# Two streams of token groups: a fixed order per engine in place of strict turns

**Profile.** One profiled execution on the slowest core, in us unless ns is written; L12 is line 12 of the kernel. 1 busy time (PEld: TensorE's weight loads), 2 busy tenths in 40 slices (PEclk: granted clock), 3 DMA queues, 4 the chain that ended last, 5 costly groups with the idle time before them and its releaser, 6 DMA issues. The chain is left out here.

```text
span 1356.9 us, 14475 instructions
## 1 busy us (share of the span) xinstructions
PE 925.3 (68%) x5077; PEld 689.3 (51%) x5077; DVE 569.3 (42%) x2185; ACT 216.7 (16%) x652; POOL 215.1 (16%) x210
## 2 busy tenths in 40 slices
PE   1599999999964944931695275485598763698453
PEld 0388898998942332321364054253466722568322
DVE  5421111111135965967411343634416357316475
ACT  1111111111111011000121131132020150120250
POOL 3491000000001011010365201101110001110110
PEclk9699998999976955965698556655597675695675
DMA  4100000000000000012022100000000000000000
GB/s 191 43 2 1 0 0 0 0 0 0 0 0 0 0 17 0 1 50 91 20 32 22 36 1 0 1 1 0 1 0 0 0 1 0 16 0 0 0 0 15
DMA packets 16144, 18.51 MB, mean 14 GB/s; under 512 B 1370, under 2 KB 12794, under 8 KB 15843
## 3 DMA queue, kind: packets, MB, share of 16 engines
q1 hardware_dynamic: 12388, 15.36, 3.3%
q0 software_dynamic: 3712, 2.61, 1.6%
HBM read 13.08 MB, written 4.88 MB: 13 GB/s over the span
## 5 line engine op out<-in xcount | busy, mean ns | idle before, releaser
L482 PE MATMUL warm_bank<-warm_operand 128*128 128x256 bf16 x1792 | 239.5, 274 | 0.0
L482 PEld LDWEIGHTS warm_bank<-warm_operand 128*128 128x128 bf16 x1792 | 178.5, 110 | 16.5
L534 DVE SCALAR_TENSOR_TENSOR cell_ring<-cell_tanh 128x8 f32<-128x8 f32 x256 | 46.2, 181 | 279.9 <-ACT cell_tanh L524 279.9
L602 PE MATMUL l_bank<-full_params,l_xn 128*128 128x128 f32 x64 | 17.0, 434 | 137.5 <-DVE l_xn L570 137.5
L561 POOL TENSOR_TENSOR mid_moments<-mid_moments,full_params 128x4 f32<-128x4 f32 x24 | 23.9, 1009 | 458.0 <-DVE mid_moments L276 458.0
L478 PE MATMUL cell_bank<-cell_ring,gate_rec 128*128 128x8 f32 x512 | 95.0, 258 | 0.0
L524 ACT ACTIVATE cell_tanh<-cell_bank 128x16 f32<-128x16 f32 x256 | 47.3, 185 | 274.1 <-PE cell_bank L478 274.1
L477 PEld LDWEIGHTS cell_bank<-cell_ring,ff_rec 128*128 128x128 f32 x512 | 79.1, 193 | 8.7 <-DVE cell_ring L534 2.4
L602 PEld LDWEIGHTS l_bank<-full_params,l_xn 128*128 128x128 f32 x64 | 11.5, 217 | 141.8 <-DVE l_xn L570 104.4
L478 PEld LDWEIGHTS cell_bank<-cell_ring,gate_rec 128*128 128x128 f32 x512 | 78.7, 194 | 0.0
L477 PE MATMUL cell_bank<-cell_ring,ff_rec 128*128 128x8 f32 x512 | 75.4, 219 | 2.4 <-DVE cell_ring L542 1.4
(11 more groups left out here) (415 smaller groups left out, 1726.4 us busy)
## 6 DMA issues: line engine op xcount, KB each, us to landing
abar_rows<-in_W_dram SPq DMA_DIRECT2D x2, 2048.0 KB
full_params<-in_full_params_dram SPq DMA_DIRECT2D x1, 3299.0 KB, 14.5
spread_params<-in_spread_params_dram SPq DMA_DIRECT2D x1, 1156.0 KB, 13.9
token_rows<-routed_rows SPq DMA_DIRECT2D x4, 272.0 KB, 2.6
expert_sums<-moe_sum SPq DMA_DIRECT2D x1, 1024.0 KB, 4.5
moe_sum<-expert_sums SPq DMA_DIRECT2D x4, 256.0 KB, 3.5
out_dram<-residual SPq DMA_DIRECT2D x4, 256.0 KB, 2.3
full_params<-in_full_params_dram SPq DMA_DIRECT2D x1, 836.5 KB
```

Of the source, the lines that this page charges most:

```text
L482: nc.tensor.matmul(warm[:, 0:WARM_N], still[:, 0:P], still[:, 0:WARM_N], start=True, stop=True)
L534: v.scalar_tensor_tensor(out=ring[:, k + 1, :], in0=act_out[:, k % 2, B:2 * B], scalar=1.0, in1=act_out[:, k % 2, 0:B], op0=ALU.add, op1=A ...
L602: last = nc.tensor.transpose(bank[:, j * P:(j + 1) * P], src[:, j, :], ident)
```

**Old kernel.**

| what | value |
|---|---|
| median of 3 runs | 1363.83 us (1352.4, 1363.83, 1364.47) |
| the profiled execution's own time | 1359.01 us |
| its span, first to last instruction | 1356.9 us |
| TensorE (PE) busy in the span | 925.3 us, 68% |
| VectorE (DVE) busy | 569.3 us, 42% |
| ScalarE (ACT) busy | 216.7 us, 16% |
| GpSimd (POOL) busy | 215.1 us, 16% |
| mean granted TensorE clock | 0.756 of full speed |

**Reference program.**

```python
x = x + _layernorm(_L0_attn_ref(_layernorm(x), ...))   # here: only its output projection is in the stage
x = x + _layernorm(_L0_ffn_ref(_layernorm(x), ...))    # a real 128x128 product and a bias
x = x + _layernorm(_L1_attn_ref(_layernorm(x), ...))   # state-space layer: 16 scans along the tokens
#   probs = softmax(x @ Wr + br); the two best of 8 experts        (router, end of the first stage)
x = x + _layernorm(_L1_ffn_ref(_layernorm(x), ...))    # mixture of experts, a stage without streams
x = x + _layernorm(_L2_attn_ref(_layernorm(x), ...))   # gated linear attention, 2 heads
x = x + _layernorm(_L2_ffn_ref(_layernorm(x), ...))    # x @ W_lin.T + low-rank parts of the 2 best of 8 experts
x = x + _layernorm(_L3_attn_ref(_layernorm(x), ...))   # Mamba-2: convolution, 4 heads, gate, norm
x = x + _layernorm(_L3_ffn_ref(_layernorm(x), ...))    # per sequence: the expert of least reconstruction loss, its adapter
return x
```

**Patch.** In the three stages a table per stage and engine gives, as a string of digits, whose piece is written next: 0 for the first stream, 1 for the second. A stream's pieces for its two groups are now one sequence, so on an engine a stream can go on to its second group while the other is still in its first. Which pieces there are, their instructions, the buffers, the banks and the waits inside a stream stay.

```diff
--- before.py
+++ after.py
@@ -107,6 +107,55 @@
     running = [part(n) for n in range(STREAMS)]
     while running:
         running = [p for p in running if next(p, "over") != "over"]
+
+
+ORDER = {
+    "l0_to_router": {
+        "vector": (
+            "1011111001010101110100000011111101010101010000001111101111110101001000101010100110111100100001010101"
+            "0111111011111111111101010101000000101010101010000010000000101010100101111110000010101010101101111001"
+            "010010001010101001101111001000010101010111111011111111111000000000000000000000"),
+        "tensor": (
+            "1010110011101011111110000011111101010010000000001110001100111111111111101010110000010100100000000011"
+            "00"),
+        "scalar": (
+            "1010110011001011001100"),
+        "gpsimd": (
+            "10101010101100110101001100"),
+    },
+    "layer2": {
+        "vector": (
+            "1111011111100100000001011111110000101110001100010111110011111010000000001011110111111111111110000000"
+            "0000000000001111111111011100101101000000000001011111110000101110001100010111110011111010000000001011"
+            "11011111111111111000000000000000000011111110000000"),
+        "tensor": (
+            "10111001101111001000100011001100111001101111001000100011001100"),
+        "scalar": (
+            "1011111110110001010000010110001100101111111011000101000001011000110010"),
+        "gpsimd": (
+            "1011001100110100110010"),
+    },
+    "layer3": {
+        "vector": (
+            "0101010101010000001111110000000000001110101101000011000101100011111111001010101010010000000000000001"
+            "0101010101010101010101111010101010101011011110101010001111111111110000001011111000001111010001100001"
+            "01000101101111111101001001011001000000000000000111100101101001011111111111111010101010101011111111"),
+        "tensor": (
+            "0101001000010001000011101110111110100000010110111100110001100000010110000111101101111110100000010110"
+            "1111100111"),
+        "scalar": (
+            "0101000000111110001111001100000000001111101111110000000000111111111100110000000000111111011111"),
+        "gpsimd": (
+            "010101000111001001110001110101"),
+    },
+}
+
+
+def in_order(parts, order):
+
+    for c in order:
+        next(parts[int(c)], None)
+    assert all(next(p, "over") == "over" for p in parts)
 
 
 class Memory:
@@ -640,19 +689,22 @@
     yield from s.step(v.tensor_tensor(k[:, 5], k[:, 7], over(k[:, 0, :, 3], E), ALU.mult))
 
 
-def run_streams(nc, phase):
+def run_streams(nc, phase, stage):
 
     with ExitStack() as ctx:
         ctx.callback(nc.all_engine_barrier)
         streams = [phase(ctx, n) for n in range(STREAMS)]
         block = ctx.enter_context(nc.Block())
 
+        def all_turns(stream, name, eng):
+            for turn in range(TURNS):
+                yield from stream[name](eng, turn)
+
         def program(name):
             def _(eng):
                 for prologue in [s[name + "_first"] for s in streams if name + "_first" in s]:
                     prologue(eng)
-                for turn in range(TURNS):
-                    by_turns(lambda n: streams[n][name](eng, turn))
+                in_order([all_turns(stream, name, eng) for stream in streams], ORDER[stage][name])
             return _
 
         block.gpsimd(program("gpsimd"))
@@ -790,7 +842,7 @@
 
         return dict(gated=gated, sync=sync, gpsimd=gpsimd, scalar=scalar, tensor=tensor, vector=vector)
 
-    run_streams(nc, stream)
+    run_streams(nc, stream, "l0_to_router")
 
 
 def moe(nc, m, w1_in, b1_in, w2_in, b2_in):
@@ -1267,7 +1319,7 @@
             vector_first=vector_first,
             gpsimd=gpsimd, scalar=scalar, tensor=tensor, vector=vector)
 
-    run_streams(nc, stream)
+    run_streams(nc, stream, "layer2")
 
 
 L3_STEPS = 41
@@ -1619,7 +1671,7 @@
             vector_first=lambda dve: dve.wait_ge(sem["zeroed"], 2),
             gpsimd=gpsimd, scalar=scalar, tensor=tensor, vector=vector)
 
-    run_streams(nc, stream)
+    run_streams(nc, stream, "layer3")
 
 
 def launch(nc, ins, out):
```

**Predicted.** Dependencies of two groups in step, not an engine, bound the three stages; half of at most some 245 us, about 35, 32 and 58 us, 125 together, gives 1239 us, 8 times in 10 between 1190 and 1300.

**After the run.** The kernel now needs 10.3% less time.

The kernel took 1221.05 us (median of 4 runs, 1215.96 to 1224.49) against 1364.15 us (median of 4 runs of the kernel before): a ratio of 0.8966, with a 95% interval from 0.8908 to 0.9024. The profiled execution took 1215.96 us, its span is 1214.2 us.

A forecast was written before the change was run, and what follows sets the result against it.

The forecast's parts named there:

- a group's own chain: Three stages: one group's work with nothing overlapped, half of a turn's busy time on four engines; about 80, 72, 138 us.
- some 245: Three stages: the most us that could go, from 826 us of turns to 581 us for two groups in sequence.
- The sum: Three stages: savings of about 35, 32 and 58 us, 125 us together, giving 1239 us.
- The half: Three stages: part of some 245 us taken as gain, 125 us; latencies, shared engines and stage ends keep the rest.
- The prediction's rival: Three stages: fixed order misfits real durations, nothing gained, some 17 more ScalarE table loads add 22 us; 1386 us; slower 0.04.
- The second part: Three stages: if real durations differ from the fixed order, an engine stands before the wrong stream's piece; nothing is gained.

**Why the prediction was right.**

**What bounded the stages: right.** The prediction said that no engine bounds the three stages, but the dependencies of two groups that run in step, and that a group's own chain is the floor, which it took as 80, 72 and 138 us. With the streams run one after the other a group alone took 70.4, 68.0 and 114.8 us. Two in sequence make 141, 136 and 230 us; with strict turns the stages took 216, 214 and 384. The prediction added up a group's work as if none of it overlapped, so its floor was too high: the 814 us of the three stages stood 308 us above the measured floor, not some 245, and the change took 142.5 of them.

**The main cause: an order in which VectorE seldom stands before a piece that isn't ready while the other stream's is.** The change gave a ratio of 0.897. Strict turns without the join between the turns gave 0.999, so that streams can go on alone is worth nothing by itself. The change's order with the join put back gave 0.920, so about three quarters of the gain (8.0 of 10.3 per cent) come from the order inside a turn, and the rest from the missing join once the streams are out of step; in the profiled executions it was 18.6 us, of which 14.0 lie in layer3. And out of step alone is little: with the second stream an eighth of a group behind by a count of instructions the ratio was 0.981, with the same lag by measured durations 0.949, and with tables in which the piece that is ready first by measured durations comes first 0.931. The order's fit makes the difference, and the prediction had it only as its rival: it took streams out of step to be enough. How far apart they run doesn't explain it in layer3, where streams 19 us apart in the order by measured lag took 365 us and streams 20 us apart in the change took 312. With the lag by count, a mask in layer2 whose operands were done at 774.93 us ran at 782.63 us, behind a scan of the other stream that waited 6.80 us. The semaphores in the traces give an estimate of the time in which VectorE stood idle in the three stages although the other stream's next instruction had what it waited for: it is about 25 us in the change and 26 with the ready-first tables, but 127 with the lag by count, 104 with that by measured durations and 87 in the kernel before. These waits don't order all the kernels, since the lag by measured durations has more of them than strict turns and is faster all the same.

**The sum: right in total, off in its terms.** The prediction took half of what lay above its floor, about 35, 32 and 58 us, together 125 us. The stages gave 21.1, 49.7 and 71.7 us, together 142.5. The half was a guess that no row supported, and that the total came within 18 us of it is in part luck: the first stage fell short, and layer2 and layer3 gained with a shorter busy time of TensorE that the sum didn't have. Small slips lie in it too: the chain was read from the first turn of each stage alone (the second turns give 85 and 144 us in the first stage and layer3, for 80 and 138), and the halves are 32, 34 and 57 us.

- First stage, 14 us less than forecast. VectorE has little left to give there, busy for 163.4 of 195.1 us. It also got 7.7 us more busy time than before (163.4 for 155.7) with the same instructions. Their durations add up to 195.5 us before and 197.1 after, so what was lost is overlap: small instructions of 0.16 us started 0.07 us apart where the twin of the other stream stood between them (398.49 to 398.86 us in the kernel before), and one that needs the instruction just ahead of it starts 0.20 us behind that one (400.74 and 400.94 us in the kernel after). The busy time was 171.4 us with the streams one after the other. The prediction took VectorE's time as fixed.
- Layer2 and layer3, 18 and 14 us more than forecast. The prediction took TensorE's time as fixed too. It fell from 125.9 to 99.7 us in layer2 and from 255.1 to 237.4 us in layer3, for the same instructions: with the granted clock at 0.58 before and 0.70 after, and at 0.70 and 0.80. That is 44 us less TensorE time, of the 121 us that the two stages gained; how much of it lay on the path isn't shown. The other 78 us are time in which TensorE stood idle before and no longer does.

**The other side.** The prediction's rival had two parts. The function tables of ScalarE would be loaded apart, 17 more loads for 22 us: there were 16 more (36 for 20), at 1.28 us each 20.5 us, and ScalarE's busy time grew by 22.4 us, but ScalarE was busy for only 58 of 164 us in layer2 and 91 of 312 us in layer3 and the stages got shorter all the same. The page "ScalarE: Activation LUTs" of the Trainium skill, section "What ACT_TABLE_LOAD costs", counts a load of about 1.28 us and a drain of about 1.38 us for each switch; this trace agrees with the load (1.28 us), and shows no such drain: the activation ahead of the load ends at 827.90 us, the load runs from 827.91 to 829.19, and the activation behind it starts at 829.21. The second part, engines before the wrong stream's piece, is real: the order that went by a count of instructions kept 1.9 of the 10.3 per cent. It hardly struck the change (by the estimate above, 25 us of VectorE's time); how the change's tables were made isn't known here.

**What stays open.** Whether the higher clock is part of the cause or only follows from the shorter stages was not separated. The kernel before and that with strict turns and no join write almost the same order; in one profile of each layer2 took 214.0 us at a clock of 0.58 with 125.9 us of TensorE's time, and 205.7 us at 0.61 with 117.8, a hint that TensorE's time there passes on to the stage almost one to one. In 13 executions of the kernel before the mean clock went from 0.744 to 0.764 while the span went from 1364.9 to 1345.8 us, so with one and the same order a higher clock goes with a shorter time; which of the two leads to the other these runs don't tell. No run held the clock. Matmuls of no use to keep it up would need a PSUM bank, and the two streams take all eight; it wasn't tried.

**What to carry to other kernels.**

Two streams that run the same program in strict turns want the same engine at the same time, and each engine then waits for both; measure one stream alone, and what two groups in sequence take below the present time is about the most that an order can win (308 us here, of which the change won 142.5). Being out of step is not enough; the order has to fit the work. An eighth of a group's lag by a count of instructions won 1.9 per cent here, the same lag by measured durations 5.1, a ready-first order by measured durations 7.0 and the change's tables 10.3. Price the busiest engine's time as it is when the streams are apart, since small instructions that overlapped with their twins no longer do.

**What the runs showed of the hardware.**

TensorE's clock moved with the order of the work, and its modelled busy time doesn't tell which level it gets. Two stretches of 10 us in layer2, windows of the kernel before and, below it, of the kernel after:

```profile
838.80:848.80 10.00, 10.00 (x36) 7.90 (x37) 0.88 (x7) 0.36 (x2) 0.00 (x0) 0.50 0.00 0
```

```profile
757.50:767.50 10.00, 8.44 (x58) 5.16 (x56) 7.66 (x14) 8.00 (x14) 0.00 (x0) 1.00 0.01 2
```

In the first TensorE was busy without a gap, with 36 matmuls, as it had been since 835.22 us after 11.62 us of idling, and was granted 0.50, the lower of its levels (1.2 GHz); in the second it was busy for 8.44 us, with 58, and was granted 1.00 (2.4 GHz). Before it rose in the kernel after, TensorE had been idle for 33.19 us and then worked from 746.44 us on with gaps of at most 0.69 us; two products of the same shape took 2.08 us at 748.22 us and 1.12 us at 751.92 us. The eight instructions of the product that makes the values took 2.08 us in the kernel before (at 787.13 us) and 1.16 us in the kernel after (at 754.54 us). The page "TensorE: Matmul & The Clock Gate" of the Trainium skill, section "What's actually happening", says that a gate lets the array's clock through at half or full rate by how busy TensorE has recently been; the two levels agree with these rows, the busy time of the profile does not order them.
